# Four chained weight layers in one kernel: a new order of loads and queues, the error scaled before a prepared sum is added, the lora factors in 64 rows, first and last two batches interleaved

## The chip, the cores and the metric

The kernel runs on one core of one Trainium2 chip, as one launch. The metric is device time in microseconds (us), the median of several runs. The engines are TensorE (PE in the rows; PEld is its weight load), VectorE (DVE), ScalarE (ACT), GpSimd (POOL) and SyncE (SP), which here issues every DMA.

## The reference

`x` is 8 batches of 128 rows of 512 floats. Four layers are added to it one after the other. Cut to what matters:

```python
# layer 0: quantized weight with a low-rank part
lora_delta = lora_B @ lora_A * 0.5
cb = codebook / max(abs(codebook))             # 8 levels
normalized = (weight + lora_delta).grouped(128) / scale
idx = searchsorted((cb[:-1] + cb[1:]) * 0.5, normalized)
w = (cb[idx] - normalized) + normalized        # straight-through form
x = x + x @ (w * scale + lora_delta).T
# layer 1: an adapter per batch, rank 16      x = x + (x @ B[id].T) @ A[id].T
# layer 2: a weight and a low-rank part per batch, rank 32
x = x + x @ W2.T + (x @ lora_A[id2]) @ lora_B_w.T * 0.5
# layer 3: a weight and 8 experts of rank 16, the best two per row gated by softmax
x = x + x @ W3.T + 2.0 * experts(x, gates)
```

## The kernel before

Since every layer but the gating is linear, the kernel first multiplies the weights together and then sends the batches through the product. Every fp32 operand of a product is split in two fp32r halves, high and low; a product is three matmuls (high-high, high-low, low-high). The high half is a ScalarE copy (`hi_of`, `w0_high`, `x_high` ...), the low half a subtraction on VectorE or GpSimd (`lo_of`, `w0_low`, `x_low` ...), and a matmul can start only after the low half.

The stages on TensorE, in order: 23 transposes of an identity to warm up; `ld`, the low-rank product of layer 0 (its two factors stand twice in the 128 rows of `lora_raw`, so that two matmuls do for three); `t2`, layer 2's factor times layer 3 (`p3c_split`); `qc`, the 8 tiles W2 x W3, `qc0a` to `qc3b`, 96 matmuls; `al`, `alt`, `t1a`, `t1b`, the small products of the adapters; `r`, the quantized weight times `qc`, four blocks of 36 matmuls, one for each group g of 128 columns; then 8 batches, each with `part_b` and `part_a` (x times `r`), `turn_v`, `add_v_b`, `add_v_a` (the adapters), the gates on VectorE, `turn_hg` and `add_experts`.

Beside the products runs the quantization of `w0` (the rows call the tile w, the instruction lists w_59) in four groups: `shift` (weight plus `ld`), `normalize` (times 1/scale), then seven `level` steps. A level is one VectorE instruction on 128x512 (compare with a threshold, times a running sum in PSUM) and between two levels of a group stands one `add_step` on ScalarE; two groups run interleaved, 0 with 1 and then 2 with 3. After the seventh: `error_of` (quantized minus normalized, VectorE), `add_back` (plus normalized), `scale_back` (times scale, ScalarE, four instructions of 128x128), `add_low_rank` (plus `ld` with an identity on its diagonal, added by `ld_identity`), `w0_high`, `w0_low`; the last releases block g of `r`. Groups 0, 2 and 3 are added on VectorE, group 1 on GpSimd, which also does the small threshold instructions, all eight `x_low` and the low halves of the per-batch factors (`a_low`, `b_low`, `l2_low`).

The order on each engine is written out by hand, call after call; semaphores join the engines. SP issues the loads in the order of the code; for the per-batch factors (`ab`, `l2`) it loads an id from SBUF with `value_load`, 16 times, and x comes behind them. `alt`'s copy, `x_high` and the rest stand in ScalarE's list among the `add_step`s; the first lines of the list after `normalize`:

```python
add_step(0, 0)
add_step(1, 0)
hi_of("qc0b")
add_step(0, 1)
add_step(1, 1)
hi_of("qc1a")
```

Of the kernel before, what the change touches and what calls it, by code (L numbers as in the profile page):

```python
# [13 lines left out]
P = 128  # L14
# [6 lines left out]
def layer_chain(nc, x, lora, consts, ids, w3c, w2_in, w0_in, ab, l2_in, b3_in, out, NE, RA, RB):  # L21
# [14 lines left out]
    RL0 = P // 2  # L36
# [12 lines left out]
    WARM_UPS, WARM_AGAIN = 13, 10  # L49
# [17 lines left out]
    with ctx:  # L67
# [20 lines left out]
        la_s, _ = sb("lora_a_split", [P, D], F32R)  # L88
# [72 lines left out]
        cb_made, thr_made = sem("codebook_made"), sem("thresholds_made")  # L161
        counted, lb_zeroed = sem("iota_made"), sem("lora_b_zeroed")
# [7 lines left out]
        q_n, q_sum, q_bias, q_err, q_back, q_scaled, q_fin, w0_lo = (  # L170
            [sem(f"quant_{n}_{g}") for g in range(G)]
            for n in ("normal", "sum", "bias", "err", "back", "scaled", "fin", "low"))
# [113 lines left out]
        def _(sp):  # L286
            sp.dma_start(la[:], lora).then_inc(ld_lora, 16)
            sp.dma_start(cst[:], consts).then_inc(ld_consts, 16)
            sp.dma_start(idt[:], ids).then_inc(ld_ids, 16)
            for k in range(KT):  # L290
                sp.dma_start(w3[:, k], rows(w3c)[:, k]).then_inc(ld_w3[k], 16)
            for i in range(2):
                sp.dma_start(w2[:, 2 * i:2 * i + 2], rows(w2_in)[:, 2 * i:2 * i + 2]).then_inc(ld_w2[i], 16)
# [4 lines left out]
            for b in range(NB):  # L298
                e = sp.value_load(idt[0:1, NB + b:NB + b + 1], min_val=0, max_val=ab.shape[0] - 1)  # L299
                sp.dma_start(abr[:, b], ab[bass.ds(e, 1)].rearrange("e p a k r -> p (e a) k r")).then_inc(ld_ab, 16)  # L300
            for b in range(NB):
                e = sp.value_load(idt[0:1, 2 * NB + b:2 * NB + b + 1], min_val=0, max_val=l2_in.shape[0] - 1)  # L302
                sp.dma_start(l2[:, b], l2_in[bass.ds(e, 1)].rearrange("e p k r -> p (e k) r")).then_inc(ld_l2, 16)  # L303
# [869 lines left out]
```

## Time and profile before

| | us |
|---|---|
| median of 3 runs (120.1 to 120.94) | 120.65 |
| the profiled execution | 120.41 |
| its span, first to last instruction | 118.4 |
| TensorE matmuls busy | 104.5 (88%) |
| VectorE busy | 76.7 (65%) |
| ScalarE busy | 64.5 (54%) |
| GpSimd busy | 35.4 (30%) |
| mean granted TensorE clock, share of full speed | 0.957 |

The 2.0 us between the profiled time and its span lie before the first and after the last instruction. Busy shares are means over stages with different limits; a stage is read from its own rows. Matmuls overlap, so a row's duration of one matmul is longer than the pitch from one to the next.

### The profile page before, as it was taken

The numbers are of one execution on the slowest core, as the hardware profiler recorded it, in microseconds if no ns is written. First come the engines' busy times: TensorE is split into PE (matmuls) and PEld (weight loads), VectorE is DVE, ScalarE is ACT, GpSimd is POOL, SyncE is SP. The second block draws the span as 40 slices with busy tenths as digits, with TensorE's granted clock in tenths as the row PEclk, the third lists the DMA queues.
The fourth block names the chain that finished last, engine by engine and source line by source line (L and its number), as shares of the span: only waits on it lengthen the run. The fifth ranks groups of instructions, "written<-read, shape, count | busy, mean of one in ns | idle before, by whom it ended". The sixth has DMA issues, their size and how long they took to land.

```text
span 118.4 us, 2027 instructions
## 1 busy us (share of the span) xinstructions
PE 104.5 (88%) x644; PEld 98.2 (83%) x644; DVE 76.7 (65%) x220; ACT 64.5 (54%) x169; POOL 35.4 (30%) x48
## 2 busy tenths in 40 slices
PE   4979569999845999999979999799999999999941
PEld 4955459999734989999969998699999999999930
DVE  5685999694999989998962211744646272745630
ACT  4459999979999989986371111141322222222312
POOL 4055999965269969800000000000000000000000
PEclk9999999999996569999999999999999999999995
DMA  2999932239994000343404040014040413202022
GB/s 82 348 347 334 347 86 60 62 80 318 375 265 118 0 6 13 76 98 100 141 0 144 3 141 0 16 32 129 14 137 6 131 71 69 89 6 89 3 89 89
DMA packets 10426, 13.34 MB, mean 113 GB/s; under 512 B 1424, under 2 KB 6928, under 8 KB 10160
## 3 DMA queue, kind: packets, MB, share of 16 engines
q1 hardware_dynamic: 10416, 13.22, 36.1%
q8 instruction: 5, 0.08, 0.3%
q14 instruction: 5, 0.04, 0.1%
HBM read 7.45 MB, written 2.10 MB: 81 GB/s over the span
## 4 chain that ended last, share of the span: by engine, by line
PE 55%; SPq 16%; DVE 15%; issue 5%; ACT 4%; DMA 1%; DVEq 0%; ACTq 0%
PE ps L913 20%; PE ps L1030 13%; PE ps L1038 10%; PE ps L1071 5%; SPq L299 3%; SPq L302 3%; SPq L300 3%; PE ps L1051 2%; SPq L303 2%; DVE level_sum L715 2%; DVE w L727 2%; PE ps L1057 2%; SPq L295 2%; DMA l<-in_l 1%; DVE qc_split L684 1%
## 5 line engine op out<-in xcount | busy, mean ns | idle before, releaser
L913 PE MATMUL ps<-qc_split,w_split 128*128 128x344 f32 (+2 forms) x144 | 23.3, 322 | 0.8 <-DVE w_split L272 0.8
L913 PEld LDWEIGHTS ps<-qc_split,w_split 128*128 128x128 f32 x144 | 22.6, 188 | 1.2 <-DVE w_split L272 1.1
L1030 PE MATMUL ps<-r_split,xt_split 128*128 128x368 f32 x96 | 17.8, 331 | 0.0
L1038 PE MATMUL ps<-r_split,xt_split 128*128 128x328 f32 x96 | 17.7, 319 | 0.0
L715 DVE SCALAR_TENSOR_TENSOR level_sum<-normalized,thr,ps 128x512 f32<-128x512 f32 x20 | 14.3, 741 | 3.3 <-ACT ps L461 3.0
L1030 PEld LDWEIGHTS ps<-r_split,xt_split 128*128 128x128 f32 x96 | 16.2, 188 | 0.0
L913 PE MATMUL ps<-p3c_split,w_split 128*128 128x324 f32 x96 | 14.8, 311 | 0.9 <-DVE w_split L695 0.9
L913 PEld LDWEIGHTS ps<-p3c_split,w_split 128*128 128x128 f32 x96 | 14.2, 188 | 1.5 <-DVE w_split L695 1.5
L1038 PEld LDWEIGHTS ps<-r_split,xt_split 128*128 128x128 f32 x96 | 14.9, 188 | 0.0
L461 ACT ACTIVATE ps<-level_sum,step 128x512 f32<-128x512 f32 x20 | 13.3, 687 | 0.9 <-DVE level_sum L715 0.9
L417 POOL TENSOR_TENSOR xt_split<-x_raw,xt_split 128x512 fp32r<-128x512 f32 x8 | 11.5, 1456 | 3.1 <-ACT xt_split L517 3.1
L913 PE MATMUL ps<-qc_split,a_split 128*128 128x256 f32 (+2 forms) x36 | 8.3, 385 | 3.3 <-DVE qc_split L684 3.3
L913 PEld LDWEIGHTS ps<-qc_split,a_split 128*128 128x128 f32 x36 | 6.8, 245 | 4.3 <-DVE qc_split L684 4.1
L684 DVE TENSOR_TENSOR r_split<-ps,r_split 128x344 fp32r<-128x344 f32 (+3 forms) x16 | 6.4, 422 | 5.5 <-ACT r_split L455 5.5
L455 ACT ACTIVATE r_split<-ps 128x344 fp32r<-128x344 f32 (+3 forms) x16 | 5.6, 377 | 7.9 <-PE ps L913 7.7
L620 ACT ACTIVATE v_rows<-ps 128x48 fp32r<-128x48 f32 x8 | 1.7, 210 | 13.2 <-issue 10.1
L1071 PE MATMUL ps<-b3t_split,hgt_split 128*128 128x328 f32 (+1 forms) x48 | 7.8, 300 | 0.7 <-DVE hgt_split L858 0.7
L630 ACT ACTIVATE gate_weights<-gate_weights 128x1 f32<-128x1 f32 x8 | 1.6, 203 | 12.3 <-DVE gate_weights L868 12.3
L1071 PEld LDWEIGHTS ps<-b3t_split,hgt_split 128*128 128x128 f32 x48 | 7.5, 194 | 0.9 <-DVE hgt_split L858 0.9
L636 ACT ACTIVATE hgt_split<-ps 128x128 fp32r<-128x128 f32 x8 | 2.2, 278 | 8.4 <-PE ps L1065 8.4
L858 DVE TENSOR_TENSOR hgt_split<-ps,hgt_split 128x128 fp32r<-128x128 f32 x8 | 2.3, 291 | 6.5 <-ACT hgt_split L636 6.5
L920 PE MATMUL ps<-ident 128*128 128x128 f32 x23 | 4.8, 400 | 1.5 <-POOL ident L345 1.5
(117 smaller groups left out, 173.0 us busy)
## 6 DMA issues: line engine op xcount, KB each, us to landing
x_raw<-in_x SPq DMA_DIRECT2D x2, 1024.0 KB, 6.8
out_dram<-out_rows SPq DMA_DIRECT2D x7, 256.0 KB, 2.0
r_split<-r_split SPq DMA_DIRECT2D x8, 204.0 KB, 2.4
w3c_raw<-in_w3c SPq DMA_DIRECT2D x4, 324.0 KB, 5.0
w_raw<-in_w SPq DMA_DIRECT2D x2, 512.0 KB, 6.9
s_hi<-t_split SPq DMA_DIRECT2D x16, 46.5 KB, 2.1
s_hi<-t_split SPq DMA_DIRECT2D x6, 93.0 KB, 7.0
lora_raw<-in_lora SPq DMA_DIRECT2D x1, 512.0 KB, 3.6
```

The source lines that it names most:

```text
L299: e = sp.value_load(idt[0:1, NB + b:NB + b + 1], min_val=0, max_val=ab.shape[0] - 1)
L300: sp.dma_start(abr[:, b], ab[bass.ds(e, 1)].rearrange("e p a k r -> p (e a) k r")).then_inc(ld_ab, 16)
L417: pool.tensor_tensor(xt[:, LO, b], xr[:, b], xt[:, HI, b].bitcast(F32), ALU.subtract)\
L455: ins = act.activation(hi, src, ACT.Copy, scale=by)
L461: act.activation(bia[:, g % 2], src, ACT.Identity, bias=step[:, 5 - s:6 - s]).then_inc(q_bias[g], 1)
L684: ins = dve.tensor_tensor(lo, src, hi.bitcast(F32), ALU.subtract)
L715: dve.scalar_tensor_tensor(dst, n, thr[:, i:i + 1], bia[:, g % 2], ALU.is_gt, ALU.mult)\
L913: mm = pe.matmul(dst, lhs(a), rhs(b), start=(first and n == 0), stop=(last and n == 3 * len(terms) - 1))
L920: pe.transpose(ps[:, RING, 0:P], ident[:], ident[:])
L1030: mm = pe.matmul(ps[:, SETS[b % 3][1], 0:CB], xt[:, u, b, k], r_cols(b, k, w), start=(k == 0 and n == 0), stop=False, skip_group_check=True)
L1038: pe.matmul(ps[:, SETS[b % 3][0], 0:CA], xt[:, u, b, k], r[:, w, k, 0:CA], start=(k == 0 and n == 0), stop=False, skip_group_check=True)
L1071: mm = pe.matmul(ps[:, SETS[b % 3][i], 0:e - a], hgt[:, b % 2, u], b3t[:, w, a:e], start=False, stop=(n == 2), skip_group_check=True)
```

## The change

1. SP loads `consts` first, then `lora`, now 64 rows and half the bytes, then the weights; `value_load` is called without limits. `l2` counts its landings in two halves.
2. `ld` is three matmuls on 64 rows instead of two on 128, so 12 instead of 8; 19 warm-up transposes instead of 23. `shift` waits until ScalarE has copied all of `ld` and not only for the matmuls.
3. The quantized weight is formed as error times scale plus a base. GpSimd forms the base, `w0` plus `ld` with its identity, beside the levels. `add_back` and `add_low_rank` go; one `add_base` on VectorE is left. `normalize` and `scale_back` move from ScalarE (16 instructions of 128x128 each) to GpSimd (4 of 128x512 each).
4. The thresholds move from GpSimd to VectorE, `w2_low(3)` from VectorE to GpSimd, five of eight `x_low` and group 1's `w0_low` from GpSimd to VectorE, the zeroing of `s_lo` from GpSimd to ScalarE.
5. `qc0a` and `qc0b` are formed together, row block by row block. ScalarE and VectorE alternate one `qc` tile with each pair of levels.
6. Batches 0 and 1, and 6 and 7, are interleaved on TensorE, with their gates cut into `gate_top` and `gate_weigh` on VectorE.

```diff
-    WARM_UPS, WARM_AGAIN = 13, 10
+    X_POOL = 3
+    WARM_UPS, WARM_AGAIN = 13, 6
...
-        def add_back(eng, g):
+        def scaled(eng, g, which):
+            return eng.tensor_tensor(nrm[:, g], (w0 if which is rscale else nrm)[:, g], by_group(which, g), ALU.mult)
+        def scale_back(eng, g):
             eng.wait_ge(q_err[g], 1)
-            eng.tensor_tensor(w0[:, g], w0[:, g], nrm[:, g], ALU.add).then_inc(q_back[g], 1)
-        def add_low_rank(eng, g):
+            scaled(eng, g, scale).then_inc(q_scaled[g], 1)
+        def add_base(eng, g):
             eng.wait_ge(q_scaled[g], 1)
-            eng.wait_ge(eye_ld, g + 1)
-            eng.tensor_tensor(w0[:, g], w0[:, g], group(ld, g), ALU.add).then_inc(q_fin[g], 1)
+            eng.wait_ge(q_base[g], 1)
+            eng.tensor_tensor(w0[:, g], nrm[:, g], w0[:, g], ALU.add).then_inc(q_fin[g], 1)
...
         def _(sp):
-            sp.dma_start(la[:], lora).then_inc(ld_lora, 16)
             sp.dma_start(cst[:], consts).then_inc(ld_consts, 16)
-            sp.dma_start(idt[:], ids).then_inc(ld_ids, 16)
+            sp.dma_start(la[0:LR], lora).then_inc(ld_lora, 16)
             for k in range(KT):
                 sp.dma_start(w3[:, k], rows(w3c)[:, k]).then_inc(ld_w3[k], 16)
+                if k == 0:
+                    sp.dma_start(idt[:], ids).then_inc(ld_ids, 16)
...
-                e = sp.value_load(idt[0:1, NB + b:NB + b + 1], min_val=0, max_val=ab.shape[0] - 1)
+                e = sp.value_load(idt[0:1, NB + b:NB + b + 1])
...
             w2_identity(0)
+            ld_identity(0)
+            ld_identity(1)
             w2_identity(1)
-            thresholds()
-            for g in range(G):
-                ld_identity(g)
+            w2_low(pool, 3)
+            normalize(0)
+            normalize(1)
+            ld_identity(2)
+            ld_identity(3)
             a_low()
+            normalize(2)
             b_low()
+            normalize(3)
+            l2_low(0)
+            base(0)
+            base(1)
+            l2_low(1)
+            base(2)
+            base(3)
+            scale_back(pool, 0)
+            scale_back(pool, 1)
             lang_bias()
...
+            pool.wait_ge(w0_lo[1], 1)
+            for b in range(X_POOL):
+                x_low(pool, b)
+            scale_back(pool, 2)
+            scale_back(pool, 3)
...
             p3_high(0)
+            hi_of("ld0")
             p3_high(1)
+            hi_of("ld1")
             p3_high(2)
-            hi_of("ld0")
-            hi_of("ld1")
-            hi_of("ld2")
             p3_high(3)
-            hi_of("ld3")
             w2_high(0)
             w2_high(1)
+            hi_of("ld2")
             w2_high(2)
             w2_high(3)
+            hi_of("ld3")
...
+            hi_of("qc0b")
+            l2_high(0)
             add_step(0, 0)
+            hi_of("qc1a")
             add_step(1, 0)
...
             def shift(g):
                 dve.wait_ge(ld_w0[min(g, 2)], 16)
-                dve.wait_ge(filled, KT)
+                dve.wait_ge(high, HIGHS[f"ld{KT - 1}"])
...
-            for s in (HI, LO):
-                pe.wait_ge(la_lo, s + 1)
-                for k in range(KT):
-                    use(f"ld{k}")
-                    mm = pe.matmul(bank(f"ld{k}"), lb_s[:, s, k * P:(k + 1) * P], la_s[:], start=(s == HI), stop=(s == LO))
...
+            pe.wait_ge(la_lo, 2)
+            for k in range(KT):
+                use(f"ld{k}")
+                product(bank(f"ld{k}"), [(lambda s: lb_s[0:LR, s, k * P:(k + 1) * P], lambda s: la_s[0:LR, s])])\
+                    .then_inc(filled, 1)
...
+            for m, h in ((0, 0), (0, 1), (1, 0), (1, 1), (2, 0), (2, 1), (3, 0), (3, 1)):
+                if h == 0:
+                    pe.wait_ge(w2_lo[m], 1)
+                qc_part(0, h, m)
...
             part_b(0, first)
-            part_a(0, first)
+            part_b(1, first)
             split(f"r{G - 1}2")
             part_b(0, [KT - 1])
-            part_a(0, [KT - 1])
+            part_b(1, [KT - 1])
+            part_a(0, [0, 1])
             turn_v(0)
-            part_b(1, [0, 1])
+            part_a(0, [2])
+            turn_v(1)
+            part_a(0, [3])
...
             y, z = NB - 2, NB - 1
...
+            part_a(z, [1, 2])
             add_experts(y)
-            part_a(z, [2, 3])
+            turn_hg(z)
+            part_a(z, [3])
             add_v_a(z)
-            turn_hg(z)
             add_experts(z)
```

GpSimd's list behind the low half of `w2`'s last block. Before, from `ld_identity` on (ab and l_70 are the per-batch factors, a_split and qc_split take their low halves):

```order
L396 TENSOR_TENSOR ld<-ld,ident 128x128 x4
L400 TENSOR_TENSOR a_split<-ab,a_split 128x512
L407 TENSOR_TENSOR qc_split<-ab,qc_split 128x4x8x16
L355 CAST lang<-ids 128x8
L357 CAST iota<-iota_i 128x8
L359 TENSOR_TENSOR lang_bias<-iota,lang 128x64
L362 TENSOR_SCALAR lang_bias<-lang_bias 128x64
L432 MEMSET s_lo 128x2232
L412 TENSOR_TENSOR qc_split<-l_70,qc_split 128x4x8x32
```

After, from `w2_low(3)` (L284) on:

```order
L284 TENSOR_TENSOR w_split<-w_raw,w_split 128x512
L264 TENSOR_TENSOR normalized<-w_59,rscale 128x512 x2
L394 TENSOR_TENSOR ld<-ld,ident 128x128 x2
L409 TENSOR_TENSOR a_split<-ab,a_split 128x512
L264 TENSOR_TENSOR normalized<-w_59,rscale 128x512
L416 TENSOR_TENSOR qc_split<-ab,qc_split 128x4x8x16
```

The four normalizations moved in between the low halves; behind these rows come the fourth of them, the two halves of `l2_low`, the four bases and the first two scalings, in the order of the diff, and only then `lang_bias` and three `x_low`.

VectorE's list where groups 0 and 1 end and group 2 begins. Before (L684 is `lo_of`, L263 `add_back(0)`, L727 `error_of(1)`, L709 and L715 the first two levels of group 2, L268 `add_low_rank(0)`):

```order
L684 TENSOR_TENSOR qc_split<-ps,qc_split 128x324
L263 TENSOR_TENSOR w_59<-w_59,normalized 128x512
L727 SCALAR_TENSOR_TENSOR w_59<-ps,cbn,normalized 128x512
L684 TENSOR_TENSOR qc_split<-ps,qc_split 128x324 x2
L709 TENSOR_SCALAR ps<-normalized,thr,step 128x512
L268 TENSOR_TENSOR w_59<-w_59,ld 128x512
L715 SCALAR_TENSOR_TENSOR level_sum<-normalized,thr,ps 128x512
```

After, from the last level of group 1 on (L730 is `error_of(1)`, L275 `add_base(0)`, L691 `lo_of("alt")`):

```order
L718 SCALAR_TENSOR_TENSOR ps<-normalized,thr,ps 128x512
L712 TENSOR_SCALAR ps<-normalized,thr,step 128x512
L730 SCALAR_TENSOR_TENSOR normalized<-ps,cbn,normalized 128x512
L275 TENSOR_TENSOR w_59<-normalized,w_59 128x512
L691 TENSOR_TENSOR al_split<-ps,al_split 32x128
L718 SCALAR_TENSOR_TENSOR level_sum<-normalized,thr,ps 128x512
```

All low halves of `qc` moved ahead of the end of groups 0 and 1, the first level of group 2 moved ahead of `error_of(1)`, and one addition is left of two.

TensorE's list at the first batches, from the last tile of `r` on. Before (L1030 `part_b`, L1038 `part_a`, L1045 `turn_v`):

```order
L913 MATMUL ps<-qc_split,w_split 128x384 x12
L1030 MATMUL ps<-r_split,xt_split 128x368 x9
L1038 MATMUL ps<-r_split,xt_split 128x328 x9
L1030 MATMUL ps<-r_split,xt_split 128x368 x3
L1038 MATMUL ps<-r_split,xt_split 128x328 x3
L1045 MATMUL ps<-ident,v_rows 128x128
```

After (L1075 `part_b`, L1083 `part_a`, L1090 `turn_v`):

```order
L954 MATMUL ps<-qc_split,w_split 128x384 x12
L1075 MATMUL ps<-r_split,xt_split 128x368 x24
L1083 MATMUL ps<-r_split,xt_split 128x328 x6
L1090 MATMUL ps<-ident,v_rows 128x128
L1083 MATMUL ps<-r_split,xt_split 128x328 x3
```

The whole `part_b` of batch 1 moved ahead of `part_a` of batch 0, which is cut into pieces around the transposes.

## Rows read from the trace of the kernel before

**Rows 1.** Busy time by stretches of 3 us: engines, PEclk the granted clock, DMA.

```profile
core 0: us, PE busy (x) PEld busy (x) DVE busy (x) ACT busy (x) POOL busy (x), PEclk, DMA share, GB/s
6.00:9.00 3.00, 2.28 (x13) 1.60 (x12) 2.47 (x10) 1.49 (x2) 1.62 (x3) 1.00 0.99 352
...
33.00:36.00 3.00, 0.98 (x5) 0.45 (x3) 3.00 (x6) 3.00 (x8) 2.52 (x2) 1.00 1.05 289
36.00:39.00 3.00, 2.18 (x20) 1.80 (x20) 2.88 (x5) 3.00 (x9) 3.00 (x3) 0.58 0.28 71
39.00:42.00 3.00, 3.00 (x11) 3.00 (x12) 2.77 (x5) 2.85 (x7) 2.78 (x3) 0.50 0.00 0
42.00:45.00 3.00, 3.00 (x17) 2.60 (x17) 2.54 (x5) 2.69 (x7) 1.94 (x3) 0.78 0.02 5
```

**Rows 2.** The chain of waits in order of time: start, length, what.

```profile
28.51 1.41 DVE level_sum L715 x2
29.92 0.41 DVE qc_split L684
30.32 1.31 DVE level_sum L715 x2
...
61.43 0.70 DVE w_split L272
62.17 5.96 PE ps L913 x36
```

**Rows 3.** Timeline: start, length, instruction, in brackets the idle time before and its releaser.

```profile
16.91 13.07 PE L913 MATMUL ps<-p3c_split,w_split 128*128 128x324 f32 x87 [0.49 <-DVE w_split L695]
...
27.98 2.39 POOL L412 TENSOR_TENSOR qc_split<-l,qc_split 128x1024 fp32r<-128x1024 f32 x1 [2.44 <-ACT qc_split L513]
...
30.47 2.79 PE L913 MATMUL ps<-qc_split,a_split 128*128 128x256 f32 x18 [0.50 <-DVE qc_split L684]
...
44.06 17.33 PE L913 MATMUL ps<-qc_split,w_split 128*128 128x344 f32 x108
```

**Rows 4.** Groups by line: count, busy us, mean ns of one, idle time before and its releasers.

```profile
L715 DVE SCALAR_TENSOR_TENSOR level_sum<-normalized,thr,ps 128x512 f32<-128x512 f32 x20 | 14.3, 741 | 3.3 <-ACT ps L461 3.0
L461 ACT ACTIVATE ps<-level_sum,step 128x512 f32<-128x512 f32 x20 | 13.3, 687 | 0.9 <-DVE level_sum L715 0.9
L417 POOL TENSOR_TENSOR xt_split<-x_raw,xt_split 128x512 fp32r<-128x512 f32 x8 | 11.5, 1456 | 3.1 <-ACT xt_split L517 3.1
...
L473 ACT ACTIVATE w<-w,scale 128x128 f32<-128x128 f32 x16 | 5.1, 400 | 0.6 <-DVE w L263 0.6
L467 ACT ACTIVATE normalized<-w,rscale 128x128 f32<-128x128 f32 x16 | 5.0, 389 | 0.1
...
L396 POOL TENSOR_TENSOR ld<-ld,ident 128x128 f32<-128x128 f32 x4 | 1.7, 454 | 0.0
```

**Rows 5.** The tile w: durations in ns, least, median, most; first and last start.

```profile
L722 DVE SCALAR_TENSOR_TENSOR w<-ps,w x4: 675/679/680, 14.4 to 17.4; 128x512 f32<-128x512 f32 x4
L727 DVE SCALAR_TENSOR_TENSOR w<-ps,cbn,normalized x4: 737/742/747, 33.3 to 56.7; 128x512 f32<-128x512 f32 x4
...
L272 DVE TENSOR_TENSOR w_split<-w,w_split x3: 684/693/1353, 40.0 to 61.4; 128x512 fp32r<-128x512 f32 x3
L263 POOL TENSOR_TENSOR w<-w,normalized x1: 1277/1277/1277, 36.4 to 36.4; 128x512 f32<-128x512 f32 x1
```

**Rows 6.** SP's id load, by its line.

```profile
L299 SPq TENSOR_LOAD <-ids x8: 267/269/473, 7.1 to 15.1; - x8
L299 SPq FUSED_REGOPS  x8: 152/152/182, 7.6 to 15.4; - x8
```

**Rows 7.** Timeline of TensorE at the first and the last batch.

```profile
76.72 0.33 PE L1045 MATMUL ps<-ident,v_rows 128*128 128x128 f32 x1 [0.77 <-DVE v_rows L853]
...
113.42 0.33 PE L1065 MATMUL ps<-ident,h_gated 128*128 128x128 f32 x1 [0.86 <-DVE h_gated L881]
...
114.44 1.33 PE L1071 MATMUL ps<-b3t_split,hgt_split 128*128 128x328 f32 x6 [0.69 <-DVE hgt_split L858]
```

More of the change, by code:

```diff
@@ L169, in layer_chain @@
         exped, dve_chain, rs_ready = sem("scale_exp"), sem("dve_chain"), sem("rscale_ready")
-        q_n, q_sum, q_bias, q_err, q_back, q_scaled, q_fin, w0_lo = (
+        q_n, q_sum, q_bias, q_base, q_err, q_scaled, q_fin, w0_lo = (
             [sem(f"quant_{n}_{g}") for g in range(G)]
-            for n in ("normal", "sum", "bias", "err", "back", "scaled", "fin", "low"))
+            for n in ("normal", "sum", "bias", "base", "err", "scaled", "fin", "low"))
+        x_lo_late = sem("x_lo_late")
         shifted, small_copied = sem("w0_plus_ld"), sem("small_copied")
@@ L396, in ld_identity, with normalize, base @@
                 pool.tensor_tensor(d, d, ident[:], ALU.add).then_inc(eye_ld, 1)
+            def normalize(g):
+                pool.wait_ge(rs_ready, 1)
+                pool.wait_ge(shifted, g + 1)
+                scaled(pool, g, rscale).then_inc(q_n[g], 1)
+            def base(g):
+                pool.wait_ge(q_n[g], 1)
+                pool.wait_ge(eye_ld, G)
+                pool.tensor_tensor(w0[:, g], w0[:, g], group(ld, g), ALU.add).then_inc(q_base[g], 1)
             def a_low():
@@ L572, in _ @@
[L572 to L575 removed]
             add_step(2, 0)
[L577 removed]
+            hi_of("alt")
             w0_high(0)
             add_step(2, 1)
[L580 removed]
             add_step(3, 0)
[L582 removed]
             add_step(2, 2)
             w0_high(1)
+            add_step(2, 3)
             hi_of("t1a")
[L586 removed]
+            add_step(3, 1)
             hi_of("t1b")
[L588 removed]
@@ L646, in _ @@
             v_high(0)
+            v_high(1)
             v_turned(0)
+            v_turned(1)
             gate_exp(0)
-            v_high(1)
             hgt_high(0)
-            v_turned(1)
-            for b in range(1, NB - 2):
+            gate_exp(1)
+            v_high(2)
+            out_copy(0)
+            hgt_high(1)
+            v_turned(2)
+            for b in range(2, NB - 2):
                 gate_exp(b)
@@ L885, in _ @@
             v_low(0)
-            for b in range(NB):
-                gates(b)
-                if b < NB - 1:
-                    v_low(b + 1)
-                hgt_low(b)
+            v_low(1)
+            gate_top(0)
+            gate_weigh(0)
+            gate_top(1)
+            hgt_low(0)
+            x_low(dve, 7)
+            gate_weigh(1)
+            v_low(2)
+            hgt_low(1)
+            for b in range(2, NB - 2):
+                gate_top(b)
+                gate_weigh(b)
+                v_low(b + 1)
+                hgt_low(b)
+            y, z = NB - 2, NB - 1
+            v_low(z)
+            gate_top(y)
+            gate_weigh(y)
+            gate_top(z)
+            hgt_low(y)
+            gate_weigh(z)
+            hgt_low(z)
         @block.tensor
```

344 lines of the change are left out of this document (161 added, 183 removed).

## The prediction

> **What bounds the kernel now.** The page gives TensorE 88% of the span, so I first looked for the 3-us windows in which it is not full or not at full speed. There is one such place, 33 to 45 us [rows 1]: in 33 to 36 it is busy .98 of 3.00 us, and after that wait it runs in the next windows at a granted clock of .58, .50 and .78, where .50 is 1.2 instead of 2.4 GHz. The timeline [rows 3] says what stands there: `qc` ends at 16.91 + 13.07 = 29.98, the adapters' products fill 30.47 to 44.06, and block 0 of `r` begins at 44.06; its first three blocks take 17.33, 5.78 each. In the chain of waits [rows 2] the last block of `r`, at 62.17, stands behind one low half on VectorE (61.43, .70), so r3 was set by the quantization, and all else behind it is TensorE: 118.4 - 62.17 = 56.2 us of r3 and batches. VectorE's level instructions stand in the chain at 28.51 and 30.32 as pairs of 1.41 us with one low half of .41 between: when ScalarE keeps up, two levels and a low half take 1.82. It does not always: 3.3 us of idle VectorE ended on ScalarE in the levels [rows 4]. So the question is when `w0_low(0)` and `w0_low(3)` come after the change, and whether TensorE reaches `r` early and at full clock.
>
> **Loads and first products.** `lora` is 268 KB smaller in what stands ahead of the weights. At 352 GB/s in the window 6 to 9 [rows 1] this is .8 us earlier. Against it: `shift(0)`, which started at 14.4 [rows 5], now waits for ScalarE's copy of `ld3`, which stands behind `w2_high(3)`; the block of `w2` behind that waits for GpSimd's second identity, and this stands behind two `ld_identity` of .454 [rows 4]. I put that at .9 later. The thresholds put eleven small instructions on VectorE; each is less than a low half of .41 [rows 2], so 4.5 at most, and VectorE is idle 1.40 of 3.00 us in the window 6 to 9 [rows 1]: I take 1.1 as an estimate of what is not hidden. The four extra `ld` matmuls and the four fewer warm-ups cost nothing, because TensorE waits for the low halves of `w3` there. `w2_low(3)` leaves VectorE: -.7, as any sum of 128x512 there [rows 5]. Net for VectorE's first level: -.8 + .9 + 1.1 - .7 = +.5, with bounds -1.5 (only the gains) and +1.3 (the loads gain nothing).
>
> **SP's id loads.** The three instructions of a load without its check lose at least FUSED_REGOPS, .152 of each [rows 6]; 16 times is 2.4 us. The factors of layer 2 so land at least 2.4 us earlier than before. `l2_high(0)` now stands in ScalarE's list ahead of `add_step(0, 0)`, and needs half of them; it should wait little. If it waited, the first biases and all levels behind them would wait with it; I bound that at +1.0 and take 0.
>
> **The levels of groups 0 and 1.** ScalarE loses normalize and scale_back, 5.0 + 5.1 us [rows 4], of which the first lay ahead of and in the first levels. Before, `error_of(0)` started at 33.3 [rows 5]. From there I count: -2.7 for the two waits on ScalarE that lie before it (of the 3.3), +1.2 for three more low halves of `qc` ahead of it (3 x .41, rows 2), -.66 for the last level of group 1, which now stands behind it, +.5 from the loads. That gives 31.6 for `error_of(0)`. The last low half of `qc`, which used to hold the adapters' products, is then done ahead of it, at about 31.5.
>
> **GpSimd.** This is the longest new list. An operation of 128x512 takes 1.28 there [rows 5]; `l2_low` in two halves is as dear as before, 2.39 for both [rows 3]. From the second w2 identity on, about 16.7 us (behind a `shift(0)` at 15.3, .9 later than 14.4, and `w2_low(3)`), stand four normalize, `a_low`, `b_low`, two `l2_low` and two bases, ten operations of about 1.28, and two `ld_identity`: 12.8 + .9 = 13.7, so the low halves of `l2` are done at 30.4. That is when `al` can begin, as before (30.47, rows 3). Two more bases and `scale_back(0)` follow: 30.4 + 3 x 1.28 = 34.3. This is later than `error_of(0)` (31.6 + .74), so GpSimd and not VectorE sets group 0. Behind it: `add_base` .69, ScalarE's high half .6, `w0_low` .69, and on VectorE about 1.2 of levels and low halves in between: `w0_low(0)` ends at 37.5. The zeroing of `s_lo` on ScalarE at the start is hidden behind the loads, and its cover would have to fail by over 2 us to count.
>
> **TensorE up to r0.** What it does between 30.47 and 44.06 at full clock can be worked out from [rows 1]: 2.5 up to 33, then .98, 2.18 x .58, 3.00 x .50, and at most 2.06 x .78: 7.9 us at most; I take 7.6, since the last window is at the half level in its first part. From 30.4 this gives 38.0, if its waits for low halves of `qc` are gone and the clock stays: .5 behind `w0_low(0)`. Bounds: 37.5, and 41.2 if the clock takes again what it took before, 2.18 x .42 + 3.00 x .50 + 2.06 x .22 = 2.9 and, by the 7.6, up to .3 more: 3.2.
>
> **r0 to r3.** Three blocks take 17.3 [rows 3], so r3 could start at 55.3. The quantization must keep up: from `error_of(0)` at 31.6 VectorE has 15 levels of .70, four errors of .74, four `add_base` and four `w0_low` of .69 [rows 5], and the low halves of `al`, `t1` and three blocks of `r`, about 4.3 together at .41 and less: 10.5 + 3.0 + 5.5 + 4.3 = 23.3, at least 54.9, and with its waits for ScalarE and GpSimd about 1 more, 55.9. Group 2 is about .7 late for its block. So r3 starts at 56.0, 6.2 before 62.17.
>
> **Batches.** In the first TensorE waited .77 for the turned `v`, in the last .86 and .69 [rows 7]. With two batches interleaved the first is covered by the other batch's `part_b` and `part_a`: -.8. At the end only the last batch's own gate and copy stay, of which I keep .85 of the 1.55: -.7. In the six between nothing changes. If the cover fails, these 1.5 stay.
>
> **Sum.** 118.4 - 6.2 - 1.5 = 110.7 for the span, with the 2.0 outside it 112.7 for an execution like the profiled one; this lay .24 under the median (120.41 and 120.65), so **112.9 us**.
>
> **What the skill has on the ports.** One w0_low of three took 1353 ns where the others took 684 and 693 [rows 5], and GpSimd's `x_low` takes 1456 in the mean [rows 4] where the undisturbed operation takes 1277. The Trainium skill, "SBUF — State Buffer", section "Who interferes with whom", says that VectorE and GpSimd share one pair of ports, that an instruction of VectorE with two inputs in SBUF contends with one of GpSimd that reads SBUF, and that the one issued first blocks the other fully. The trace agrees as far as that one row goes. It speaks against this change, which fills GpSimd with such operations while VectorE forms the same kind of sums; the levels, which read PSUM, would be free of it.
>
> **Rivals.** *Ports (C).* An `add_base` or `w0_low` on VectorE that stands behind a busy GpSimd costs 1353 - 684 = .67 more. Eight such operations lie between 34 and 56, and GpSimd is busy for about six of them (scalings until 36, three `x_low`, two scalings again): 6 x .67 = 4.0, all on the quantization's path, which has no slack: 116.9. For it speaks the one row, against it that two of the three did not meet it although GpSimd was busy 2.78 of 3.00 us [rows 1, 5]. Chance .13.
> *The clock (B).* TensorE falls to half level in 30 to 45 again, because single waits of `al`, `alt`, `t1` stay. Before, its work of 33 to 44 ran at .58, .50 and .78 after a window that was busy .98 [rows 1]; once more the same would cost 3.2, of which the quantization's own date hides nothing: 116.1. For it: the chain `al`, turn, copy, `alt` has waits of its own in any order. Against: the long waits for `qc` are gone. Chance .15. By the Trainium skill, "TensorE: Matmul & The Clock Gate", Part 1, the throttled level is the default and activity releases it, which goes with these windows.
> *GpSimd sets the time, slower (D).* Between 16.7 and the first scaled error stand 13 operations of 128x512 (and two small). Every .1 us on each is 1.3 us on `w0_low(0)`, and the bases and scalings of groups 2 and 3 come late too. The gain of 7.7 is used up at 1.28 + .59 = 1.87 per operation, and at 2.0 it is 13 x .72 = 9.4 less the .5 of slack: 112.9 + 8.9 = 121.8, slower by 1%, with TensorE idle and at half level on top of it, 122 to 123. For it: one operation in the port conflict loses .2 to .7 us. Against: the mean of `x_low`, 1456 [rows 4], is the worst group here, and gives +2.3, less .5, 114.7. Chance .06.
> *It doesn't do what it says (E).* The levels still wait for ScalarE (its list has eight `qc` copies and two `l2_high` between the steps), the clock falls again, and the last batches keep their waits: +2.7 + 3.2 + 1.5, 120.3. Chance .04.
>
> **How the numbers follow.** The forecast (A, 110.4 to 114.7, the low end from a `shift(0)` that is not late, -.9, a full cover of the last waits, -.85, and no wait in group 2, -.7, the high end from GpSimd at 1456) has .62; B .15 at 116.1; C .13 at 116.9; D .06; E .04. The range of 8 in 10 takes in A, B and most of C: 110.4 to 116.9. A measurement of this kernel tells 1% from no change. Faster by more than 1%: A, B, C, .90; within 1%: E and the milder half of D, .05; slower: .05.
>
> **What would show it.** In the changed profile: r0 starts near 38 and r3 near 56; no window with a clock of .50 between 33 and 45; `error_of(0)` near 31.6; the first scaling on GpSimd ends at 34.3 with operations of 1.28; `al` starts near 30.4; no wait before the first `turn_v`, one of about .8 at the last `turn_hg`. I am wrong on the mechanism if r0 starts after 41, if GpSimd's operations are over 1.5 in the mean, if VectorE's `add_base` and `w0_low` take 1.3, or if the first level starts after 21 because ScalarE waits for `l2`.

## The result and the profile after

The changed kernel takes 113.87 us in the median of 4 runs (112.96 to 115.04), beside 120.8 for the kernel before on the same chip: a ratio of 0.942, 95% interval 0.929 to 0.955. The forecast was 112.9. The profiled execution took 113.13 us with a span of 110.9, where 112.7 and 110.7 were forecast. Of this and other kernels some executions are 1 to 3 us longer, those at a mean clock of 1.000 (114.61 and 115.04 here) for a reason that no trace shows; they are left out of the ratios, but for the 114.61, and times below are medians of the others.

TensorE is busy 103.7 us (93% of the span), VectorE 78.4, ScalarE 58.4 (64.5 before), GpSimd 34.3.

The windows of 3 us, columns as in [rows 1]:

```profile
6.00:9.00 3.00, 1.66 (x7) 1.32 (x8) 2.81 (x6) 1.62 (x4) 2.88 (x4) 0.95 1.03 392
9.00:12.00 3.00, 3.00 (x9) 1.87 (x8) 2.11 (x3) 3.00 (x6) 2.38 (x3) 0.50 1.00 309
12.00:15.00 3.00, 3.00 (x13) 1.90 (x12) 2.96 (x10) 2.08 (x5) 1.74 (x4) 0.50 1.08 368
...
33.00:36.00 3.00, 3.00 (x33) 2.77 (x32) 3.00 (x5) 2.56 (x6) 1.35 (x2) 1.00 0.00 0
36.00:39.00 3.00, 2.95 (x20) 2.62 (x19) 3.00 (x7) 1.99 (x3) 2.51 (x5) 1.00 0.03 5
39.00:42.00 3.00, 3.00 (x23) 3.00 (x22) 2.84 (x6) 2.67 (x5) 0.12 (x1) 1.00 0.00 0
```

The hole of 33 to 36 and the low clock behind it are gone. A new one has come: behind a window of 1.66 of 3.00 busy us the clock is at .50 (1.2 GHz) from 9 to 15, where the kernel before had 1.00 in all windows from 3 to 21. It had that even behind a window that was hardly busier:

```profile
12.00:15.00 3.00, 1.70 (x12) 1.50 (x12) 3.00 (x5) 3.00 (x8) 2.83 (x5) 1.00 0.99 348
15.00:18.00 3.00, 2.06 (x12) 1.54 (x11) 3.00 (x7) 2.94 (x10) 2.99 (x7) 1.00 0.26 74
```

TensorE's timeline after the change:

```profile
7.34 4.35 PE L954 MATMUL ps<-lora_a_split,lora_b_split 64*128 64x512 f32 x12 [1.71 <-DVE lora_b_split L745]
...
16.95 14.35 PE L954 MATMUL ps<-p3c_split,w_split 128*128 128x324 f32 x96
31.13 3.41 PE L954 MATMUL ps<-qc_split,a_split 128*128 128x256 f32 x24
...
38.42 11.64 PE L954 MATMUL ps<-qc_split,w_split 128*128 128x344 f32 x72
50.39 11.64 PE L954 MATMUL ps<-qc_split,w_split 128*128 128x344 f32 x72 [0.32 <-DVE w_split L288]
...
106.05 0.33 PE L1110 MATMUL ps<-ident,h_gated 128*128 128x128 f32 x1 [0.60 <-DVE h_gated L905]
```

These answer to [rows 3, 7]. r0 begins at 38.42 (44.06 before), 5.64 earlier. r2 waits .32, and r3 begins half way through the last 11.64, at 56.2 (62.17 before): 6.0. From r3's end at 62.03 to the end are 48.9 us, where it was 118.4 - 68.13 = 50.3: 1.4. The sum is 7.4 of the 7.5 us of span. r0 has no wait in front of it: TensorE, late from its low clock, and `w0_low(0)` come even.

GpSimd's normalizations and scalings, and VectorE's first levels and errors, by their lines (least, median, most in ns; first and last start):

```profile
L264 POOL TENSOR_TENSOR normalized<-w,rscale x4: 1042/1044/1377, 16.4 to 23.1; 128x512 f32<-128x512 f32 x4
L264 POOL TENSOR_TENSOR normalized<-normalized,scale x4: 1049/1051/1427, 33.7 to 52.3; 128x512 f32<-128x512 f32 x4
L712 DVE TENSOR_SCALAR ps<-normalized,thr,step x4: 796/805/810, 21.2 to 37.0; 128x512 f32<-128x512 f32 x4
L730 DVE SCALAR_TENSOR_TENSOR normalized<-ps,cbn,normalized x4: 744/748/751, 32.8 to 51.5; 128x512 f32<-128x512 f32 x4
```

VectorE's and GpSimd's waits from 15 to 40 us (us in total, times, longest):

```profile
DVE qc_split L691 <- ACT qc_split L470: 1.3, 1, 1.3
...
DVE level_sum L718 <- ACT ps L476: 0.2, 1, 0.2
```

```profile
POOL normalized L264 <- DVE normalized L730: 3.0, 2, 2.0
```

In the levels VectorE hardly waits for ScalarE now (.2 us, against 3.0 of [rows 4]). But its first level starts at 21.2, 2.1 later than before and not .5: it stands in the list behind the low half of `qc0a`, and VectorE waits 1.3 us for ScalarE's copy of that tile, which TensorE fills late at its low clock. And GpSimd waits 2.0 us for `error_of(0)` before its first scaling.

### The profile page after: what moved, and what is told of

It reads as the page before. It is cut to its first block, busy times and chain, and to the rows that moved or that the text cites. A ratio compares the mean times of both kernels' runs of the same rounds, so it can differ in the third digit from the quotient of the medians.

```text
span 110.9 us, 1975 instructions
## 1 busy us (share of the span) xinstructions
PE 103.7 (93%) x644; PEld 97.5 (88%) x644; DVE 78.4 (71%) x234; ACT 58.4 (53%) x139; POOL 34.3 (31%) x41
## 4 chain that ended last, share of the span: by engine, by line
PE 59%; DVE 17%; ACT 12%; issue 5%; DMA 3%; SPq 0%; ACTq 0%; DVEq 0%
PE ps L954 22%; PE ps L1075 13%; PE ps L1083 12%; ACT ps L476 7%; DVE level_sum L718 6%; PE ps L1116 5%; DMA lora_raw<-in_lora 3%; PE ps L1096 3%; PE ps L1102 2%; DVE qc_split L691 2%; DVE ps L712 2%; DVE normalized L730 1%; PE ps L1090 1%; PE ps L1110 1%; ACT qc_split L470 1%
## 5 line engine op out<-in xcount | busy, mean ns | idle before, releaser
L1075 PE MATMUL ps<-r_split,xt_split 128*128 128x368 f32 x96 | 17.7, 331 | 0.0
L1083 PE MATMUL ps<-r_split,xt_split 128*128 128x328 f32 x96 | 17.7, 320 | 0.0
L1075 PEld LDWEIGHTS ps<-r_split,xt_split 128*128 128x128 f32 x96 | 16.1, 188 | 0.0
L1083 PEld LDWEIGHTS ps<-r_split,xt_split 128*128 128x128 f32 x96 | 14.9, 189 | 0.0
L954 PE MATMUL ps<-p3c_split,w_split 128*128 128x324 f32 x96 | 14.3, 310 | 0.0
L691 DVE TENSOR_TENSOR r_split<-ps,r_split 128x344 fp32r<-128x344 f32 (+3 forms) x16 | 6.2, 421 | 2.5 <-ACT r_split L470 2.4
L264 POOL TENSOR_TENSOR normalized<-normalized,scale 128x512 f32<-128x512 f32 x4 | 4.6, 1144 | 8.6 <-DVE normalized L730 8.6
L874 DVE TENSOR_TENSOR v_rows<-ps,v_rows 128x48 fp32r<-128x48 f32 x8 | 1.7, 208 | 6.9 <-ACT v_rows L622 6.9
L645 ACT ACTIVATE out_rows<-ps 128x328 f32<-128x328 f32 (+1 forms) x16 | 5.2, 378 | 2.4 <-PE ps L1116 2.4
L954 PE MATMUL ps<-lora_a_split,lora_b_split 64*128 64x512 f32 x12 | 4.3, 529 | 1.7 <-DVE lora_b_split L745 1.7
```

The costliest lines, as they stand in the source:

```text
L264: return eng.tensor_tensor(nrm[:, g], (w0 if which is rscale else nrm)[:, g], by_group(which, g), ALU.mult)
L645: act.activation(outs[:, b % NOUT, a:e], ps[:, SETS[b % 3][i], 0:e - a], ACT.Copy)\
L691: ins = dve.tensor_tensor(lo, src, hi.bitcast(F32), ALU.subtract)
L954: mm = pe.matmul(dst, lhs(a), rhs(b), start=(first and n == 0), stop=(last and n == 3 * len(terms) - 1))
L1075: mm = pe.matmul(ps[:, SETS[b % 3][1], 0:CB], xt[:, u, b, k], r_cols(b, k, w), start=(k == 0 and n == 0), stop=False, skip_group_check=True)
L1083: pe.matmul(ps[:, SETS[b % 3][0], 0:CA], xt[:, u, b, k], r[:, w, k, 0:CA], start=(k == 0 and n == 0), stop=False, skip_group_check=True)
```

## The experiments

**Warm-ups and the clock.** The changed kernel again, with 23 transposes (e1, below) and with 27 (e12: 14 in place of 10):

```diff
-    WARM_UPS, WARM_AGAIN = 13, 6
+    WARM_UPS, WARM_AGAIN = 13, 10
```

> The changed kernel with 23 warm-up transposes again instead of 19. In its profile TensorE is busy 1.66 of 3.00 us in the window 6 to 9 and then runs at a granted clock of .50 from 9 to 15. Theory 1 (the quantization on VectorE sets r0, TensorE is even with it): with four more transposes the pause ahead of ld shrinks from 1.71 to about 1.0 us, the clock stays at 1.00, ld and t2 take about 2 us less, qc starts 1 to 1.5 earlier, and since the first level stands behind qc0a's low half on VectorE (20.76) it moves up with it, by up to 1.3; r0 starts between 37.1 and 38.4, the time is 0 to 1.3 us less. Rival: TensorE alone sets the time and all of about 2 us is gained. Second rival: the clock falls all the same and nothing changes.

> The changed kernel as it is, to stand beside the others on their chip: 112.9 to 114 us, r0 near 38.4, r3's end near 62.0. If the fall of the clock in 9 to 15 decides its time, executions without that fall should be shorter by 1 to 1.5 us; if something else does, they are not.

> The changed kernel with 27 warm-up transposes. With 23, ld still stands behind a pause of .3 to 1.2 us, and some executions show the fall of the clock in 9 to 15 (mean granted clock .967 to .969, about 113.0 us) where the others do not (.996 to 1.000, 111.5 to 112.0). 27 take TensorE to about 7.0 us, where ld can begin. Theory (the pause ahead of ld is what lets the clock fall): the pause is under .3, no execution shows .50 there, the mean clock is .99 or more in all of them and the median 111.4 to 111.8 us. Rival 1: the fall comes in some executions all the same, so it hangs on something else. Rival 2: the extra transposes hold up ld, which begins later than 7.3, and the time rises by up to .5.

e1 took 111.72 us (111.45 to 111.98; ratio to the kernel before 0.933, 0.929 to 0.938), all six executions at a mean clock of .996 or more.

The changed kernel beside other runs (c_after, called the control below) took 111.70 and 111.89 where its mean clock was .982 and .984, and 112.89 at .969 (ratio 0.937, 0.929 to 0.944). Its profile is of the 111.89: the clock is .54 and .89 in the windows 9 to 12 and 12 to 15, so it is back at full well before 15; `qc` runs from 15.05, r0 starts at 37.26, and the span is 109.7. A fall that is over so soon costs nothing that shows here. Three more executions took 114.25 to 114.43 at a clock of 1.000. So the second half of that expectation, that executions without the fall are shorter, does not hold; what lengthens these three stays open.

e12 took 111.97 (111.64 to 112.09; 0.936, 0.931 to 0.940), .2 more than expected, and not one of its six executions had the fall (.995 to 1.000). e1's windows, and its timeline at `qc` and r0:

```profile
9.00:12.00 3.00, 3.00 (x19) 1.94 (x18) 2.45 (x3) 2.94 (x6) 1.73 (x3) 1.00 0.97 300
12.00:15.00 3.00, 2.44 (x16) 1.53 (x15) 2.95 (x10) 1.92 (x5) 1.74 (x4) 1.00 1.05 362
```

```profile
14.40 2.06 PE L954 MATMUL ps<-p3c_split,w_split 128*128 128x324 f32 x12 [0.56 <-DVE w_split L284]
...
37.07 11.65 PE L954 MATMUL ps<-qc_split,w_split 128*128 128x344 f32 x72 [0.37 <-DVE w_split L288]
```

`qc` begins 2.55 earlier than in the profile after, VectorE's first level at 19.8 instead of 21.2, r0 at 37.07, 1.35 earlier, and the span is 109.6 instead of 110.9. So what a fall up to 15 costs is not TensorE's own 2.5 us but the 1.35 by which VectorE's levels are late; the wait of .32 in front of r2 is the same in both. 23 transposes gain nothing on those executions of the changed kernel whose fall is short. e12's 27 transposes end where `ld` begins (7.15, no wait); the time is that of e1 within the intervals.

At full clock the start of the chain that ended last is no longer TensorE's. In e1 it runs from the landing of `w2` through GpSimd and ScalarE to the copy of `ld3` that `shift(0)` waits for (L389 is `w2_identity`, L394 `ld_identity`, L488 `w2_high`, L467 the copy):

```profile
10.27 0.75 POOL w_raw L389
11.01 2.02 POOL ld L394 x2
13.03 0.71 POOL w_raw L389
...
13.76 1.15 ACT w_split L488 x2
14.92 0.48 ACT ld L467
```

```profile
L394 POOL TENSOR_TENSOR ld<-ld,ident x4: 452/750/1055, 11.0 to 19.1; 128x128 f32<-128x128 f32 x4
```

The first two `ld_identity` took 2.02 together, the last two about .45 each, as all four did before [rows 4]. While the first two ran, VectorE formed low halves of `w3`, sums with two inputs in SBUF, and one of these took 1.32 us where the shortest took .82. It looks like the conflict that the experiment on the ports, below, makes on purpose. No run moves these two to another place, so that they lose about 1.1 us on this chain by it is read from the trace and not tested.

**ScalarE's copy of ld3 ahead of two copies of w2.**

```diff
+            hi_of("ld3")
             w2_high(2)
             w2_high(3)
-            hi_of("ld3")
```

> The changed kernel with 23 warm-ups and ScalarE's copy of ld3 ahead of w2_high(2) instead of behind w2_high(3). With 23 warm-ups alone ld3's copy ran near 14.8 and shift(0) at 15.5 behind it, after .6 us of idle VectorE. Theory 1 (VectorE has no other slack from shift to w0_low): shift(0) and the first level come .5 to .6 earlier, r0 .37 earlier (the rest is TensorE's), the wait of .32 at r2 goes: -.5 to -.7 us, 111.1 us or less. Rival: w2_high(2) and (3) come .6 later, so qc waits for w2's low halves and the gain is lost: 0.

112.03 us (0.937, 0.932 to 0.942): no gain over e1. `shift(0)` did begin earlier, at 15.1 and not 15.5, but in its profiled execution the clock fell (.50 in 9 to 15) in spite of 23 transposes, and the first level was at 21.0. Its six executions show the price of that fall by themselves: 112.91 and 113.0 us at .969 and .967, 111.58 to 112.1 at .998 to 1.000, 1.1 us apart.

The pause ahead of `ld` does not decide by itself whether the clock falls. The 23 transposes took 5.17 us in e1, 4.54 in e11 and 4.09 in e8 (below), so the pause was .31, 1.18 and 1.40; the clock fell in e11 and stayed at 1.00 in e8. All eight profiles with the fall have a pause of 1.18 to 1.74, and where the pause is gone (e12) no execution fell. What decides between is open.

**Who sets the first scaling.** e1 with two more sums of 128x512 ahead of it:

```diff
+            spare((0, 2))
             scale_back(pool, 0)
```

> The changed kernel with 23 warm-ups and two more sums of 128x512 (results not used, 1.28 us each) on GpSimd right ahead of scale_back(0). With 23 warm-ups alone GpSimd's fourth base ended at 31.65 and scale_back(0) began at 32.31, behind error_of(0), r0 at 37.07. Theory 1 (VectorE's error sets scale_back(0); GpSimd has .66 us to spare): scale_back(0) begins near 34.2, r0 1.5 to 2.0 later, the end too. The prediction's step (GpSimd's list sets it, no slack): r0 2.6 later. Rival (slack behind it hides it, since w0_low(0) could come later): less than .5.

113.69 us (0.947, 0.941 to 0.953) against e1's 111.72 (0.933): +2.0 by the medians, 1.6 by the ratios. The scalings began at 34.3 instead of 32.3 and r0 at 39.16 instead of 37.07. GpSimd's timeline in e1 and then in e8:

```profile
32.30 1.05 POOL L264 TENSOR_TENSOR normalized<-normalized,scale 128x512 f32<-128x512 f32 x1 [0.66 <-DVE normalized L730]
```

```profile
31.80 2.57 POOL L422 TENSOR_TENSOR spare<-l 128x512 f32<-128x512 f32 x2
34.34 2.04 POOL L265 TENSOR_TENSOR normalized<-normalized,scale 128x512 f32<-128x512 f32 x2
```

GpSimd had .66 us to spare, behind VectorE's error, and 2.57 - .66 = 1.9 is what the path should pay; the scaling came 2.04 later, r0 2.09. The prediction's statement that GpSimd has nothing to spare gives 2.6 and is out; but the rival D is near: half an operation more on GpSimd and it is the bound. The profiled execution took 115.59 us, and its trace shows why. Behind TensorE's waits for the late sums the clock falls, and the four blocks of `r` take 25.75 instead of twice 11.65:

```profile
36.00:39.00 3.00, 1.30 (x9) 1.19 (x9) 3.00 (x5) 1.78 (x3) 1.86 (x5) 0.91 0.03 5
39.00:42.00 3.00, 2.85 (x10) 2.85 (x11) 2.84 (x6) 2.15 (x5) 0.00 (x0) 0.50 0.00 0
42.00:45.00 3.00, 3.00 (x13) 3.00 (x12) 3.00 (x6) 3.00 (x8) 2.39 (x2) 0.50 0.00 0
```

**Normalize and scale_back on ScalarE again**, 32 instructions of 128x128 in place of GpSimd's 8 of 128x512:

```diff
-            normalize(0)
-            normalize(1)
...
-            scale_back(pool, 3)
...
             hi_of("t2b")
+            normalize(0)
+            normalize(1)
...
             hi_of("r11")
+            scale_back(3)
```

> The changed kernel with normalize and scale_back on ScalarE again (16 instructions of 128x128 each, about .39 a piece, 10 us in all) instead of GpSimd. Theory 1 (the move off ScalarE is what gave VectorE its pace): the first biases come 1.5 to 3 us later, VectorE waits for them in the levels, r0 comes 1 to 3 us later and r3 2 to 4 us later; the time rises by 2 to 4 us. Rival (GpSimd's list is the bound at w0_low(0), 34.3 in the prediction): w0_low(0) comes earlier with GpSimd freed of eight operations, no loss or a gain.

116.3 us (0.975, 0.967 to 0.982), 4.4 more than the changed kernel's 111.89 beside it, above the range expected. Its waits of TensorE and two of its windows:

```profile
PE ps L967 <- DVE w_split L288: 1.6, 2, 1.1
...
PE ps L967 <- DVE qc_split L704: 1.4, 1, 1.4
...
PE ps L967 <- DVE al_split L704: 0.5, 1, 0.5
```

```profile
39.00:42.00 3.00, 2.42 (x13) 2.28 (x13) 2.68 (x5) 2.62 (x5) 0.00 (x0) 0.78 0.00 0
42.00:45.00 3.00, 3.00 (x16) 3.00 (x16) 3.00 (x6) 2.87 (x7) 1.56 (x2) 0.65 0.00 0
```

r0 begins at 39.73, 2.5 later than in the control (37.26), the old waits for `qc` are back, and behind them the clock falls to .65 to .78 and makes three blocks of `r` take 18.86 instead of 17.33 [rows 3]; r3 waits 1.05 for `w0_low(3)`. So taking back the move off ScalarE costs 4.4 of the 8 us gained in these executions, part of it through the clock.

**The limits of the id loads.**

```diff
+                e = sp.value_load(idt[0:1, NB + b:NB + b + 1], min_val=0, max_val=ab.shape[0] - 1)
```

> The changed kernel with the limits of the id loads put back. The pitch of a load goes from .81 to about 1.1 us, so the first half of l2 (12 loads) lands about 3.5 us later, near 22. Theory 1: l2_high(0), which ran at 21.07 without a wait in ScalarE's list ahead of add_step(0, 0), now waits about 1 us, the levels of groups 0 and 1 and w0_low(0) with it, r0 and the end come 0.8 to 1.2 later. Rival: VectorE and ScalarE have slack there and nothing changes (within .3). Second rival: x lands later and the first batches wait: no, x is needed only behind 50 us.

114.39 us (0.959, 0.953 to 0.964). Its profile has the same fall of the clock as the profile after. In it `l2_high(0)` waited 2.1 us for its load and ran at 23.0 instead of 21.07, r0 began at 39.62 instead of 38.42, and the span was 112.1, +1.2 on 110.9, as expected.

**The ports.** Eight more sums on GpSimd between 37 and 57:

```diff
             lang_bias()
+            spare((0, 2))
...
             scale_back(pool, 2)
+            spare((2, 5))
             scale_back(pool, 3)
+            spare((5, 8))
```

> The changed kernel with eight more sums of 128x512 on GpSimd (two SBUF inputs, results not used) in the holes of its list between 37 and 57: two behind scale_back(1), three between scale_back(2) and (3), three behind that. Port theory: an add_base or w0_low on VectorE that meets one takes up to 1.35 us instead of .68, about six of eight do, and r2 and r3 come 2 to 4 us later. Theory 1 (ports don't count on this path): add_base and w0_low stay below .8 in the mean, the time within .3 us of the changed kernel.

114.44 us (0.955, 0.948 to 0.963), 112.2 of span, 2.5 more than the control's 109.7. `add_base` and `w0_low` in it, and TensorE at r2 and r3:

```profile
L277 DVE TENSOR_TENSOR w<-normalized,w x4: 681/1580/1781, 34.4 to 53.8; 128x512 f32<-128x512 f32 x4
L290 DVE TENSOR_TENSOR w_split<-w,w_split x4: 671/679/911, 36.6 to 56.4; 128x512 fp32r<-128x512 f32 x4
```

```profile
50.81 5.96 PE L964 MATMUL ps<-qc_split,w_split 128*128 128x344 f32 x36 [1.83 <-DVE w_split L290]
57.40 5.95 PE L964 MATMUL ps<-qc_split,w_split 128*128 128x344 f32 x36 [0.63 <-DVE w_split L290]
```

In the changed kernel the same lines take 673/684/693 and 668/684/690. So the mechanism of rival C is real: up to 1.1 us on one operation, and 2.1 on the path, 1.5 more in front of r2 than in the control and .63 in front of r3. It is absent from these sums in the changed kernel because GpSimd does nothing large when VectorE forms them (it is busy .12 of 3.00 us in 39 to 42), not because it was never there. Where the two meet and VectorE is first, GpSimd pays: the second scaling takes 1427 instead of 1051. By the Trainium skill, "SBUF — State Buffer", section "Who interferes with whom", an instruction of VectorE with two inputs in SBUF and one of GpSimd that reads SBUF need the same ports, and the one issued first blocks the other. The traces agree: 1781 ns instead of 693 for VectorE, 1427 instead of 1051 for GpSimd.

**The old order of the batches** (the lines of the kernel before for TensorE, VectorE and ScalarE from the first `part_b`, `v_low` and `v_high` on):

```diff
-            part_b(0, first)
-            part_b(1, first)
+            part_b(0, first)
+            part_a(0, first)
```

> The changed kernel with the batches in the old order on TensorE, VectorE and ScalarE (no interleaving of 0 with 1 and of 6 with 7). Theory 1: the stretch from the end of r3 to the end of the span goes from 48.9 back to about 50.3, +1.4 us, with waits of about .8 before the first turn_v and .9 and .7 before the last turn_hg and add_experts; nothing ahead of r3's end moves. Rival: the interleaving saved nothing, the earlier end of r did: within .3 us of the changed kernel.

114.05 us (0.948, 0.941 to 0.956), against 0.937 (0.929 to 0.944) for the changed kernel; these intervals overlap, so the finding rests on the trace. From r's end at 61.65 to the end of the span are 50.25 us, +1.35, with the waits of [rows 7]:

```profile
PE ps L1071 <- DVE v_rows L869: 0.9, 2, 0.8
PE ps L1091 <- DVE h_gated L900: 0.9, 1, 0.9
PE ps L1097 <- DVE hgt_split L874: 0.7, 1, 0.7
```

**The kernel before without its idle TensorE:**

```diff
+            FILL = (0, 0, 8, 10)
...
                 for m in range(KT):
+                    for _ in range(FILL[m] if h == "a" else 0):
+                        pe.transpose(bank("alt")[:, 2 * P:3 * P], ident[:], ident[:])
                     split(f"qc{m}b")
...
+            use("alt")
             t1_main("a")
-            use("alt")
```

> The kernel before with 8 and 10 extra transposes on TensorE (results not used) in its two waits for low halves of qc, 33.3 to 34.5 and 35.2 to 36.8, so that it is not idle there. Clock theory: the clock stays at 1.00 from 33 to 45, the adapters' products take about 3 us less and r0 starts near 41 instead of 44.06. Theory 1 (the quantization sets r3): r0 comes earlier, but the blocks of r then wait for w0_low, r3 starts at 61.4 to 62.2 as before and the time stays within .8 us of the kernel before. Rival: TensorE is the bound throughout, the end comes about 3 us earlier.

The time is that of the kernel before: 1.000, 0.996 to 1.005. Its five shortest executions, 119.26 to 119.78 us, ran at a mean clock of .994 to .998. The kernel before took 119.12 to 119.79 in eight of nine executions at .977 to .983 beside them, and 120.05 to 120.32 in six at .954 to .957, the level of its profile. The profile of e6 is of an execution of 123.16 us, at .960. Windows of it, and the wait that came instead:

```profile
36.00:39.00 3.00, 2.46 (x30) 1.99 (x29) 3.00 (x6) 3.00 (x8) 3.00 (x3) 1.00 0.58 151
39.00:42.00 3.00, 1.92 (x12) 1.65 (x12) 2.66 (x4) 3.00 (x9) 2.81 (x3) 1.00 0.00 0
42.00:45.00 3.00, 2.47 (x11) 2.38 (x12) 2.77 (x6) 2.58 (x6) 1.93 (x2) 0.69 0.02 5
45.00:48.00 3.00, 3.00 (x12) 3.00 (x12) 2.70 (x6) 1.88 (x5) 3.00 (x3) 0.50 0.07 13
```

```profile
PE ps L913 <- DVE al_split L684: 1.6, 1, 1.6
```

The clock stays full to 42, and TensorE gains nothing: it comes earlier to the product that needs the low half of `alt`, which VectorE forms behind group 0, and waits there 1.6 us; r0 starts at 44.27. Behind that wait the clock falls after all, three blocks of `r` take 19.87 instead of 17.33, and r3 starts at 64.91. So the low clock of [rows 1] was in the main a result of the late quantization: holding it up is worth nothing against the executions of the kernel before at .977 to .983, and at most the .7 us by which those at .954 to .957 are longer. A fall that lasts into `r` is a loss of its own, here and in e8.

**Two attempts to go further:** `w0_low(0)` ahead of the first level of group 3 and `w0_low(1)` on GpSimd, with 23 transposes (e9), and `ld3` early too (e10).

```diff
-            pool.wait_ge(w0_lo[1], 1)
+            w0_low(pool, 1)
...
+            w0_low(dve, 0)
             level(3, 0)
-            w0_low(dve, 0)
...
-            w0_low(dve, 1)
```

> The changed kernel with 23 warm-ups, w0_low(0) ahead of the first level of group 3 on VectorE, and w0_low(1) on GpSimd as in the kernel before. With 23 warm-ups alone TensorE waited .37 before r0 and .32 before r2. Theory 1: the first wait goes with the swap (w0_low(0) .65 earlier), the second with .68 us less on VectorE ahead of group 2: -.7 us against 23 warm-ups alone, about 111.0 us. Rival: w0_low(1) on GpSimd meets add_base or w0_low on VectorE (up to 1.4 us instead of .68) and the .3 at r2 grows instead: 0 to +.5.

> 23 warm-ups, w0_low(0) ahead of the first level of group 3, w0_low(1) on GpSimd, and ScalarE's copy of ld3 ahead of w2_high(2). Without the last of these TensorE waited .66 before r2. Theory 1: that wait falls to .1 or less, r0 stays at 36.6, 111.1 to 111.3 us. Rival: group 2 hangs on ScalarE's list (its biases and the high halves of r) and r2 keeps its wait: 111.8.

111.79 (0.932, 0.928 to 0.937) and 111.86 us (0.933, 0.928 to 0.938): both within the interval of e1, so both expectations of a gain missed. In e9 r0 came at 36.61 without a wait, as expected, but the wait before r2 grew from .32 to .66: `w0_low(2)` came only .1 earlier although VectorE had .68 less to do, so group 2 does not hang on VectorE's busy time alone. e10's profile had the fall of the clock (.50 in 9 to 15), and its r2 still waited .34. The chain that ended last in e9 points to ScalarE: from 39.22 to 44.88 it runs through nothing but ScalarE's `add_step`s and its copies of `t1` and `r`, as it does in e1 from 39.21 to 45.00. That is the rival of e10's expectation; no run takes work off ScalarE there, so it is read from the trace and not tested. None of the versions is clear of e1, the fastest plain edit of the changed kernel.

**What no run separates.** No run takes back the order of the loads, the 64 rows of `lora`, the base with its one sum fewer on VectorE, or the new place of the low halves of `qc`. What each is worth is argued from the rows and not shown.

## Why the prediction was right, and where its steps were not

The total, r0 (38.0, measured 38.42), r3 (56.0, 56.2) and the batches (-1.5, -1.4) came out close, but two errors of about equal size and other sign stand in the middle: GpSimd was through its list 1.36 earlier than forecast, VectorE's error came 1.25 later. That r0 is so close to its forecast is therefore in part luck. Without the fall of the clock it stands at 37.07, .9 before it (e1).

1. *GpSimd sets group 0* failed. The step put an operation at the 1.28 of an addition; the multiplications took 1.04 (the first 1.38). GpSimd was through its list at 31.64, not 33.0: .66 of this is the four normalizations, .34 their earlier start (16.36 for 16.7). `scale_back(0)` began at 33.67 behind `error_of(0)`, where 33.0 was forecast behind GpSimd. e8 shows the slack (.66 in e1).
2. *`error_of(0)` at 31.6* was 32.84. Of the four terms, +.5 for the first level was mis-sized: 2.1 in the profile; the other three were .4 better than forecast. About .75 is there at full clock too (19.8 in e1 against 19.1). There `shift(0)` is 1.14 late, where -.8 + .9 was forecast; the two `ld_identity` in front of it, put at .454 each, took 2.02 together. The 1.1 for the thresholds did not show, since VectorE still waits .55 behind them for the copy of `ld3`. It rests on a wrong reading: in the window 6 to 9 VectorE is idle .53 us [rows 1], and 1.40 is what TensorE's weight loads (PEld, 1.60) leave. The other 1.35 came through a wait that I did not see, the low half of `qc0a` ahead of the first level in VectorE's list, and TensorE late for it. So the first level did start after 21, but not for the reason named (`l2_high(0)` ran without a wait).
3. *The four fewer warm-ups cost nothing* failed, and this is the lesson of the case. TensorE does wait there, for the low half of `lora_b` and not of `w3`, so their own time is free. But the wait ahead of `ld` came to 1.71 us, where the kernel before had none, and the clock fell behind it, at a place where rival B did not look. The fall cost 1.35 in the profile after against that of e1, 1.1 between executions of e11, and nothing that shows in the two executions of the control where it was short.
4. *ScalarE's relief* and *the levels at 1.82 for two and a low half* held: VectorE's waits in the levels fell from 3.0 to .2, and e5 gave 4.4 of the gain back. The id loads held with a larger size than their lower bound: a pitch of .81 instead of 1.10, .29 each; e3 cost 1.2.
5. *The clock (B)* in 33 to 45 did not fall, because its cause, the late low halves, was gone; e5, which brings them back, has the fall back, and so has e8 by other waits in that stretch. *The ports (C)* cost nothing on the eight sums where the rival looked, for the reason that e4 shows; ahead of the levels, where it did not look, e1's chain has two operations of 2.02 together instead of .9, by the same conflict as it seems. *D* did not come: GpSimd was .66 to 2.0 us from being the bound.
6. *The batches*: of the 1.55 at the end .60 stayed (.85 was kept in the forecast), and the first wait went. The waits are 1.7 less and the stretch 1.4 shorter, so about .3 came back in other places.

## What to carry to other kernels

Filler work ahead of TensorE's first product is not free to remove. Look at the pause that grows there and at the granted clock behind it, and at what stands in line behind that product, since the loss can reach the end through another engine's list: TensorE lost 2.5 us here, and the 1.35 that counted went through VectorE's.

Moving work to an idle engine pays if it is priced there from the same operation (1.04 for a product by a broadcast factor, 1.28 for a sum) and if it does not run beside VectorE's sums of two inputs in SBUF: look for operations that became longer, not only for waits. And a low clock may follow from the bound and not be the bound: fill the idle time (e6), and if the time stays, the wait that comes instead is what to work on.

## What was not expected of the hardware

GpSimd's product of 128x512 with a broadcast second factor took 1.04 us where its sum of two full operands took 1.28; whether the product or the broadcast makes it shorter was not separated. Executions of one and the same kernel differ in whether the clock falls: two of six of e11 fell, none of six with 27 transposes, and a longer pause (1.40, e8) can pass without a fall that a shorter one (1.18, e11) has. An operation of VectorE that is held by GpSimd shows as a longer operation (1781 ns), not as idle time, so a list of waits misses it.
